# A graph network in one pass over the rows: TensorE's order at the turn's end, earlier statistics, and weight blocks copied by VectorE

**Profile.** The page is one execution under the profiler, slowest core; times in us unless marked ns, Lnnn a source line. Parts: engine busy times, 40 slices in busy tenths (PEclk is TensorE's granted clock), DMA queues, the critical chain, the costliest instruction groups (busy, mean ns, idle before and its releaser), DMA issues.

```text
span 1055.2 us, 19835 instructions
## 1 busy us (share of the span) xinstructions
PE 954.8 (90%) x6590; PEld 728.6 (69%) x6590; DVE 823.1 (78%) x3062; ACT 656.2 (62%) x1359; POOL 649.4 (62%) x612
## 2 busy tenths in 40 slices
PE   2899999998989999999999999987899999978983
PEld 1677777776766777776777777755677777766762
DVE  5769999999776888887687878776488888967860
ACT  4556777667656767676667676756466656635750
POOL 0655554555475667677776566772344588877765
PEclk9689999999789999999899999998699999989995
DMA  4423433344234344444445343533355666346500
GB/s 131 118 83 118 139 108 105 97 125 132 82 105 155 110 122 115 126 112 136 125 130 146 96 129 92 142 109 118 113 150 167 162 172 158 90 126 170 135 29 27
DMA packets 131721, 126.81 MB, mean 120 GB/s; under 512 B 104911, under 2 KB 107937, under 8 KB 131523
## 3 DMA queue, kind: packets, MB, share of 16 engines
q1 hardware_dynamic: 111658, 96.46, 30.6%
q0 software_dynamic: 19136, 28.89, 11.4%
q10 hardware_dynamic: 826, 0.19, 0.1%
HBM read 76.68 MB, written 49.47 MB: 120 GB/s over the span
## 4 chain that ended last, share of the span: by engine, by line
PE 56%; DVE 23%; ACT 8%; POOL 5%; issue 4%; SPq 1%; DMA 1%; POOLq 0%; DVEq 0%
PE N L592 21%; PE F L575 15%; PE F L688 6%; DVE st L958 6%; PE F L569 5%; DVE S L1043 5%; PE F L586 4%; PE F L578 4%; POOL out L517 3%; DVE z L1130 3%; DVE hits L1021 2%; DVE R L1010 2%; POOL G L499 2%; ACT z L811 2%; ACT state L788 1%
## 5 line engine op out<-in xcount | busy, mean ns | idle before, releaser
L499 POOL DMA_INDIRECT G<-neigh_table,q_idx x300 | 315.0, 1050 | 192.3 <-issue 85.3
L484 POOL DMA_INDIRECT xg<-in_x,x_idx x200 | 216.6, 1083 | 166.6 <-ACT zx L856 83.4
L1010 DVE TENSOR_TENSOR R<-R,N 128x480 f32<-128x480 f32 x200 | 124.3, 642 | 73.3 <-PE N L592 73.3
L958 DVE BATCH_NORM_STATS2 st<-R 128x6 f32<-128x96 f32 x1000 | 164.6, 243 | 9.0 <-DMA R<-in_x 4.9
L811 ACT ACTIVATE z<-R,shift,rstd 128x96 f32<-128x96 f32 x400 | 157.1, 458 | 0.4 <-DVE shift L987 0.4
L819 ACT ACTIVATE h<-F,bias 96x640 f32<-96x640 f32 x80 | 58.8, 784 | 149.6 <-PE F L688 149.6
L517 POOL DMA_INDIRECT out<-R,end_idx x98 | 115.3, 1177 | 38.7 <-issue 28.6
L1043 DVE TENSOR_TENSOR_SCAN S<-same,S,state 97x640 f32<-97x640 bf16 x60 | 93.0, 1549 | 38.4 <-ACT state L788 37.4
L586 PE MATMUL F<-h,WS 97*97 97x512 f32 (+1 forms) x320 | 102.5, 449 | 17.5 <-ACT h L819 16.6
L788 ACT ACTIVATE gb<-F 97x640 f32<-97x640 f32 x100 | 69.9, 699 | 63.1 <-PE F L569 45.9
L569 PE MATMUL F<-ident,z 128*97 128x128 f32 x600 | 89.0, 285 | 12.1 <-ACT z L856 9.3
(11 more groups left out here) (139 smaller groups left out, 1837.2 us busy)
## 6 DMA issues: line engine op xcount, KB each, us to landing
R<-in_x SPq DMA_DIRECT2D x40, 480.0 KB, 5.1
out<-R SPq DMA_DIRECT2D x40, 480.0 KB, 2.8
neigh_table<-T SPq DMA_DIRECT2D x60, 240.0 KB, 2.5
TD<-neigh_table SPq DMA_DIRECT2D x60, 240.0 KB, 4.2
x_slots<-xg SPq DMA_DIRECT2D x20, 480.0 KB, 4.5
G<-neigh_table,q_idx POOLq DMA_INDIRECT x300, 2.6
R<-x_slots SPq DMA_DIRECT2D x10, 480.0 KB, 4.0
XS<-x_slots SPq DMA_DIRECT2D x20, 240.0 KB, 4.9
```

The lines of the kernel that those rows point to most:

```text
L484: pool.indirect_dma_start(out=xg[:, u, k, :], out_offset=None, in_=x, in_offset=bass.IndirectOffsetOnAxis(ap=x_idx[:, n * UNIT + k:n * UNI ...
L499: pool.indirect_dma_start(out=G[:, c % GB, k, :], out_offset=None, in_=table[l], in_offset=bass.IndirectOffsetOnAxis(ap=q_idx[:, c * HALF ...
L958: last = nc.vector.bn_stats(st[:, col + k, :], rows[:, k, :])
```

**Old kernel.**

| | before |
|---|---|
| median of 3 runs | 1060.77 us (1055.45 to 1061.08) |
| the profiled execution, its time | 1057.02 us |
| the profiled execution, its span | 1055.2 us |
| TensorE matmuls busy | 954.8 us, 90% |
| VectorE busy | 823.1 us, 78% |
| ScalarE busy | 656.2 us, 62% |
| GpSimd busy | 649.4 us, 62% |
| DMA | 126.81 MB, 120 GB/s |
| TensorE busy in 330 to 530 us (gathering turns) | 196.24 of 200 us, granted clock 0.97 |
| TensorE, VectorE busy in 80 to 290 us (loading turns) | 194.17, 191.47 of 210 us, granted clock 0.97 |
| from one first layer to the next, gathering turns | 352.79 to 370.56 us: 17.77 us |

**Computes.**

```python
h = jnp.maximum(_layernorm(x, axis=-1), 0.0)
for i in range(3):                                   # _L0_gnn_ref
    msg = h[src]
    s = jax.ops.segment_sum(msg, dst, num_segments=N_NODES)
    h_neigh = s / jnp.maximum(deg, 1.0)[:, None]
    h = h @ W_self.T + b + h_neigh @ W_neigh.T       # relu but for the last
x = x + h
h = jnp.maximum(_layernorm(x, axis=-1), 0.0)
ea = edge_attr @ W_edge.T + b_edge                   # _L1_gnn_ref
aggr = jax.ops.segment_sum(jax.nn.relu(h[src] + ea), dst, num_segments=N_NODES)
h = (1.0 + eps) * h + aggr
x = x + jax.nn.relu(h @ W1.T + b1) @ W2.T + b2
```

**Change tried.** TensorE computes the first layer of the next unit at the end of a turn, ahead of the products "second" (between the two of them in loading turns), and a0 of the next turn ahead of the last of them. a1 opens the next turn. The two W1 products, and their drains, are exchanged in the first 40 units. The products of the search are moved back behind the second layer. VectorE takes the statistics of the unit two ahead before the scans, not behind the own unit's. At the start, the raw weights are transposed into N0 and N1, VectorE copies the twelve blocks of W4, ScalarE normalises the first unit before it copies the other weights, and the second unit's rows are loaded ahead of the indices. The loads of the last four units are issued at the end of a turn's queue.

```diff
@@ def uses(turn)
-        u["F0"] = ["weights"]
+        u["N0"], u["N1"] = ["weights"], ["w_self"]
@@ sync
-            sp.dma_start(own_rows(0), unit_rows(x, 0)).then_inc(x_in[0], 16)
+            for unit in range(2):
+                sp.dma_start(own_rows(unit), unit_rows(x, unit)).then_inc(x_in[unit], 16)
...
-                if turn + 3 < UNITS:
+                if turn + 3 < min(UNITS, PAIRS + RING):
                     load(turn + 3)
...
+                if PAIRS + RING <= turn + 3 < UNITS:
+                    load(turn + 3)
@@ tensor
+            def first_layer(unit):
+
+                pe.wait_ge(z1t_full, 2 * (unit + 1))
+                claim("F0", unit, "h1")
+                claim("F1", unit, "h1")
...
+            def last_layer(turn, k):
+
+                name, g = (("F2", ga), ("F1", gb))[k]
+                pe.wait_ge(done[name], nth(name, turn, "w1"))
+                claim(f"N{k}", turn, "second")
+                tall(f"N{k}", g, W2[:], H)
...
-                if search is not None:
-                    spread_src(turn, 2 * search, 0)
                 if l:
-                    gathered(0)
+                    gathered(turn, 1)
...
                 if search is not None:
-                    key_rows(turn, 0)
-                if l:
-                    gathered(1)
+                    spread_src(turn, 2 * search, 0)
                 if first and unit < PAIRS:
                     second_layer("F1", 1)
...
+                if search is not None:
+                    key_rows(turn, 0)
...
-                if second:
-                    w = W1S if before < PAIRS else W1
+                if second and before < PAIRS:
+                    claim("F1", turn, "w1")
+                    wide("F1", W1S[:], gb[:], H)
+                    claim("F2", turn, "w1")
+                    wide("F2", W1S[:], ga[:], H)
+                elif second:
                     for k, (name, g) in enumerate((("F2", ga), ("F1", gb))):
...
+                if load is None and unit + 1 < PAIRS:
+                    first_layer(unit + 1)
                 if second:
-                    pe.wait_ge(done["F2"], nth("F2", turn, "w1"))
-                    claim("N0", turn, "second")
-                    tall("N0", ga, W2[:], H)
+                    last_layer(turn, 0)
                 if search is not None:
                     spread_src(turn, 2 * search + 1, 1)
+                if layer_of(turn + 1)[0]:
+                    gathered(turn + 1, 0)
+                if load is not None and unit + 1 < PAIRS:
+                    first_layer(unit + 1)
                 if second:
-                    pe.wait_ge(done["F1"], nth("F1", turn, "w1"))
-                    claim("N1", turn, "second")
-                    tall("N1", gb, W2[:], H)
+                    last_layer(turn, 1)
@@ scalar
-                    drain("F2", turn, "w1", ga[0:H, :], H)
-                    drain("F1", turn, "w1", gb[0:H, :], H)
+                    for name, g in (("F1", gb), ("F2", ga)) if before < PAIRS else (("F2", ga), ("F1", gb)):
+                        drain(name, turn, "w1", g[0:H, :], H)
@@ vector
+            dve.wait_ge(full["N1"], 1)
+            for j in range(H // 32):
+                for i in range(4):
+                    last = nc.vector.tensor_copy(W4[32 * i:32 * i + 32, j, :], Nb["N1"][32 * j:32 * j + 32, 0:H])
+            last.then_inc(done["N1"], 1)
...
                     last.then_inc(z2_dve, 1)
+                ahead = unit + 2
+                if ahead < UNITS:
+                    dve.wait_ge(x_in[ahead % RING], 16 * (ahead // RING + 1))
+                    statistics(own_rows(ahead), UNIT)
...
                     last = statistics(own_rows(unit), 0)
-                    if unit + 2 < UNITS:
+                    if ahead < UNITS:
                         n = 2 * UNIT
-                        ahead = unit + 2
-                        dve.wait_ge(x_in[ahead % RING], 16 * (ahead // RING + 1))
-                        last = statistics(own_rows(ahead), UNIT)
```

More of the change, by code:

```diff
@@ L339, in _ @@
                              v[cut + off:N_EDGES].rearrange("(t p) -> t p", t=1)).then_inc(loaded_rows, 16)
-            for unit in range(1, 3):
-                sp.dma_start(own_rows(unit), unit_rows(x, unit)).then_inc(x_in[unit], 16)
+            sp.dma_start(own_rows(2), unit_rows(x, 2)).then_inc(x_in[2], 16)
             first = SLOTS - COLS
@@ L598, in _ @@
             pe.wait_ge(loaded_w, 16 * 5)
+            nc.tensor.transpose(Nb["N1"][0:H, 0:H], w_raw[:, 0, :], ident[0:H, 0:H]).then_inc(full["N1"], 1)
             for n in range(5):
-                last = nc.tensor.transpose(F["F0"][0:H, n * H:(n + 1) * H], w_raw[:, n, :],
+                last = nc.tensor.transpose(Nb["N0"][0:H, n * H:(n + 1) * H], w_raw[:, n, :],
                                            ident[0:H, 0:H])
[L602 to L606, removed]
+            last.then_inc(full["N0"], 1)
             def edge_keys():
                 pe.wait_ge(rows_ready, 1)
+                claim("N0", 0, "rows")
                 for k in range(3):
@@ L653, in messages, with gathered @@
                 wide(name, WE[:], ea[:, u], H, zx[:, u * HALF:(u + 1) * HALF, 0:H])
+            def gathered(turn, u):
+                l, pair = layer_of(turn)
+                c = 2 * pair + u
+                pe.wait_ge(g_in[c % GB], 16 * HALF * ((l - 1) * CHUNKS // GB + c // GB + 1))
+                claim("F2", turn, f"a{u}")
+                wide("F2", WS[:], state[:, cols(c)], K1, G[:, c % GB])
+            def first_layer(unit):
[4 more added lines that the diff above has]
+                    for i in range(4):
+                        rows, lo = slice(32 * i, 32 * i + 32), 512 * (i % 2)
+                        last = nc.tensor.matmul(F[f"F{i // 2}"][0:H, lo:lo + COLS // 2], W4[rows, j, :],
+                                                z1t[rows, j].rearrange("p t r -> p (t r)"),
+                                                start=j == 0, stop=j == H // 32 - 1)
+                        if j == H // 32 - 1 and i % 2:
+                            last.then_inc(full[f"F{i // 2}"], 1)
+            def last_layer(turn, k):
[3 more added lines that the diff above has]
+                tall(f"N{k}", g, W2[:], H)
+            pe.wait_ge(done["N1"], 1)
+            first_layer(0)
+            pe.wait_ge(done["N0"], 1)
+            pe.wait_ge(loaded_b, 16 * 7)
+            pe.wait_ge(consts_dve, 4)
             for turn in range(TURNS):
@@ L660, in _ @@
                 l, pair = layer_of(turn)
[L662 to L667, removed]
                 def layer(name, h, what, k):
@@ L680, in _ @@
                     key_rows(turn, 1)
[L681 to L693, removed]
+                if first and unit >= PAIRS:
                     pe.wait_ge(z1_full, 2 * (unit + 1))
@@ L756, in _ @@
                     edge_rows(turn, mail, 1)
-                if second:
-                    w = W1S if before < PAIRS else W1
+                if second and before < PAIRS:
[4 more added lines that the diff above has]
+                elif second:
                     for k, (name, g) in enumerate((("F2", ga), ("F1", gb))):
                         claim(name, turn, "w1")
-                        if before >= PAIRS:
-                            pe.wait_ge(h_mixed, 2 * (before - PAIRS) + k + 1)
-                        wide(name, w[:], g[:], H)
+                        pe.wait_ge(h_mixed, 2 * (before - PAIRS) + k + 1)
+                        wide(name, W1[:], g[:], H)
                 if load is not None:
@@ L797, in _ @@
                 act.dma_start(m[H:K1, 0:H], b.rearrange("(a f) -> a f", a=1)).then_inc(loaded_b, 16)
[L798 to L805, removed]
             def normalise_first(unit, u, tiles):
@@ L822, in _ @@
             act.wait_ge(consts_dve, 4)
-            act.wait_ge(loaded_b, 16 * 7)
             act.wait_ge(shift_ready, 1)
             normalise_first(0, 0, range(UNIT))
+            act.wait_ge(full["N0"], 1)
+            for n, (m, w) in enumerate(((WS, 0), (WN, 1), (WE, 2), (W1, 3), (W2, 4), (W1S, 3))):
+                last = nc.scalar.activation(m[0:H, 0:H], Nb["N0"][0:H, w * H:(w + 1) * H], ACT.Copy)
+            last.then_inc(done["N0"], 1)
+            act.wait_ge(loaded_b, 16 * 7)
             for turn in range(TURNS):
@@ L874, in _ @@
                     drain("F1", turn, "z1", hb[:], K1)
[L875 to L880, removed]
                 if l:
@@ L888, in _ @@
                 normalise(2)
+                if l:
+                    drain("F2", turn, "a1", state[:, cols(2 * pair + 1)], K1)
+                    normalise(2)
                 if first and turn < PAIRS:
                     drain("F0", turn, "h2", ha[:], K1)
+                    normalise(2)
                 elif first:
                     drain("F0", turn, "h1", ha[:], K1)
-                normalise(2)
-                if l:
-                    drain("F2", turn, "a1", state[:, cols(2 * pair + 1)], K1)
```

(23 more changed lines are left out.)

**Predicted.** TensorE was taken to bound gathering turns, VectorE to set loading turns. From 1060.8 us, adding 44 (gathering) and 10 (loading), less 5 (start), gave about 1110 us; predicted 1108 us, between 1068 and 1126, slower by over 0.5% at 0.82.

**Effect.** Change in run time: +14.1%.

The changed kernel takes 1208.0 us (median of 4 runs, 1203.48 to 1212.15) against 1059.9 us of the kernel before beside it; the ratio is 1.1405, with a 95% interval from 1.1352 to 1.1459. It is slower by 148 us.

The account below looks back on a forecast made before the run.

Parts of the forecast that it names:

- The gathering turns: Twenty turns of 17.77 us, bound by TensorE: each gets some 2.2 us longer, 44 us in all.
- a wait of 1.9 us for VectorE's longer stretch: Gathering turns: VectorE needs about 6.9 us from last product to second sum product, TensorE has some 5.0 us of work.
- 0.9 us for the exchanged W1 products: Gathering turns: the W1 product needing gb follows the transposes filling it, so ScalarE's 0.70 us drain with handovers is open.
- 0.6 us of small gaps: Gathering turns: small gaps of 0.6 us or so that go, subtracted from the added waits.
- The loading turns: Ten turns set by VectorE: first layer ahead of the last product adds a wait, 0 to 2.8 us, likeliest 1; 10 us.
- only change place: Loading turns: VectorE sets the time and the moved statistics add no work, but VectorE comes to its sum 1.70 us earlier.
- The start: TensorE's 9.86 us wait for the first rows falls by some 5 us, with weight copies off ScalarE's way.
- The strongest other way: VectorE's chain fits into TensorE's time; gaps and start remain as gain, about 1044 us; faster by over 0.5% got 0.13.

**Why the prediction was right in its direction and wrong in its size.**

The prediction forecast 1108 us: two new waits in the turns that gather neighbours, 1 us more in each loading turn, and 5 us gained at the start. Measured were 1208.0 us against 1059.9 us. Two steps failed: what waits add to a loading turn was put at 1 us and is 3.8 us, and TensorE's clock, which fell behind such waits, was in no term of the sum; it cost about 67 us.

The main cause of the slowdown is that two moves of the change meet. The first layer and the next gathered product were taken away from behind a turn's last product and put ahead of it, so TensorE has little left to do while VectorE works from that product to the scans; and ten statistics (1.70 us) were put into just that stretch of VectorE. TensorE then stands idle in front of the sum products (1.85 to 1.91 us in most loading turns, 1.21 and 0.30 us in a gathering turn). Behind such waits its granted clock fell to half, for about 10 us or more in each of nine loading turns, and in five of the twenty gathering turns. With the statistics alone put back, the kernel took 1102.0 us and not 1208.0 us: 106 us less. With the first layer and the gathered products also at their old places, the early statistics cost only 15 us (1146.4 against 1131.5 us).

- The gathering turns. The prediction gave them 2.2 us more each, 44 us in all: a wait of 1.9 us for VectorE's longer stretch, 0.9 us for the exchanged W1 products, less 0.6 us of small gaps. Measured: 17.77 to 20.31 us in most of them, so 2.54 us. The waits are there by name: 1.21 and 0.30 us for the scans, 0.80 us for ScalarE's drain of gb, which the W1 product that now comes first reads. Right in mechanism and nearly in size; twenty turns of it are 51 us. But all twenty together took 83.6 us more (356.9 to 440.5 us), and the rest is the clock.
- The loading turns. The prediction put a new wait at 0 to 2.8 us, 1 us in the likeliest case. Measured: 21.9 to 29.3 us, so 7.4 us. With extra products that nobody reads in TensorE's waits the turn took 25.65 us: 3.8 us are waits, more than the top of what was allowed, and 3.6 us are the clock. The step that failed in the waits is that the statistics "only change place" there: with them early the turn is 1.55 us longer (24.1 to 25.65 us), because VectorE now comes to its sums before the last product is there (it stands 3.53 us for it), and does the statistics after it, with TensorE waiting. The rest of the 3.8 us is the search's products moved back (1.0 us, by exclusion), the exchanged W1 products (0.6 us), and the first layer ahead of the last product (0.7 us), by runs that put these back one after the other.
- The clock. No term of the sum had it: each new wait was priced by its own length, and the products behind it at the speed of the trace before. This is the larger miss. In the changed kernel the granted clock is 0.50 in 9.9 us behind the wait of a loading turn, and 1.00 up to the end of that wait; by the mean clock there are some 289 us at the lower level, 124 us before. With TensorE kept busy in its waits in front of the scans and the mean, by work that the kernel doesn't need, the ratio to the kernel before fell from 1.1405 to 1.0775, so about 67 us of the 148 us are the clock: the ten loading turns took 26.7 us less, the twenty gathering turns 30.5 us less.
- The start. Forecast 5 us less, measured 4.5 us: the first layer starts at 14.54 us and not at 19.00 us.
- The row from which the prediction took the 1.70 us of the moved statistics is that of the gathered rows' statistics, which do not move. The moved ones take as long (1.69 us), so by luck nothing hangs on it.
- The strongest other way, that VectorE's chain would fit into TensorE's time, did not happen. Without the early statistics it nearly did (0.18 us of wait for the scans in a gathering turn), and the kernel still took 1102.0 us, for the exchanged W1 products and the search's.

Put together by ratios to the kernel before: 0.063 for the clock (1.1405 to 1.0775), 0.044 for the waits of the early statistics (1.0775 to 1.0339; worked out from the turns it is 20 x 1.59 + 10 x 1.55 = 47 us), and 0.034 for the rest, by the lengths that most turns have: the exchanged W1 products in the gathering turns (18.72 - 17.77 us, twenty times: 19 us), the search's products, the exchange and the first layer in the loading turns (24.1 - 21.9 us, ten times: 22 us), less 4.5 us at the start.

The Trainium skill, page "TensorE: Matmul & The Clock Gate", section "HAM oscillation — how this bites in real kernels", describes a loop in which TensorE waits once in each pass and runs each next stretch at the lower clock; the loading turns here agree, once every 29.3 us. In the loop that the Trainium skill describes there the waits are for transfers, of some 3 to 5 us; here the clock fell behind a wait of 1.9 us for VectorE, and the measurement decides.

What stays open is which of the search's products holds the loading turns by 1.0 us, what the first layer moved ahead would do with the W1 products in their old order, and why the clock fell behind some waits in gathering turns and not behind others of the same length.

**What to carry to other kernels.**

Before work is moved ahead of a product on one engine, count what that engine still has to do while the next engine works on the product, and do not lengthen that next engine's stretch in the same change: without the other, the early statistics cost 15 us and the first layer moved ahead gained 29 us (beside the exchanged W1 products); with the first layer ahead, the early statistics cost 106 us. A new wait of TensorE in a loop may cost more than its length, since the products behind it can run at half speed; whether they do can be tried by filling the wait with products that nobody reads. When two products are exchanged, see whether the one that now comes first reads what was just filled: here that opened its drain as a gap, and a second one behind it, 2.09 us in a turn of 17.77 us.

**What the runs showed of the hardware that was not expected.**

Behind a wait of 1.85 to 1.91 us in eight loading turns the granted clock fell to 0.50, for about 10 us in seven of them and some 14 us in one, and back to 1.00; in two of these eight it fell only with the next wait, of about 1.0 us. In a ninth, whose wait was 6.04 us, it was down for some 14 us. With extra products in front of the wait of 1.9 us it fell in most of these turns behind the next one, of 1.01 us. The kernel before ran its loading turns, in which no wait of TensorE was longer than 0.8 us, at 1.00 (81 to 256 us). In gathering turns waits of 1.21 to 1.26, 0.30 and 0.80 us came turn after turn with the clock at 1.00 (419 to 560 us), until it fell once behind a wait of 1.27 us. And adding work to the engine that bounds the kernel made it faster, by 52 us with extra products in one place and about 70 us with extra products in two.
